# Per-sample channel mixing with residual on one Trainium2 core: storing 8 KB runs from column-tiled products

## The chip, the cores and the metric

One core of one Trainium2 chip runs the kernel. The metric is device time in microseconds (us), the median of three runs: 170.1 us (170.06 to 170.24). TensorE is the matrix engine (PE in the rows, its weight loads PEld), VectorE is DVE, ScalarE is ACT, GpSimd is POOL, SyncE is SP. SBUF is the on-chip memory of 128 partitions, PSUM the accumulator memory with 8 banks of 512 fp32 values a partition. DMA engines carry data between HBM and SBUF.

## The reference

All values are fp32. `x` is 128 samples of 64 channels by 1024 positions (33.5 MB), and the output has the same size. A small network turns each sample's 128 condition values into 8 softmax weights, which mix 8 sets of 64x64 matrices and biases:

```python
h = gelu(embedding @ W0 + b0)
h = gelu(h @ W1 + b1)
att = softmax((h @ W2 + b2), axis=-1)            # 128 x 8
agg_w = einsum('bk,koi->boi', att, weight)       # 128 x 64 x 64
agg_b = att @ bias_k
return x + einsum('boi,bih->boh', agg_w, x) + agg_b[:, :, None]
```

## The kernel before

The core works on 32 tiles of 1 MB. A tile is two pairs of samples; a pair lies as 128 partitions (2 samples x 64 channels) by 1024 positions. SP loads tiles into `ring` (20 slots), at most four in flight, since each of four semaphores is waited for before it is used again (`load`, lines 118 to 135). From tile 20 on a load also waits until the slot's earlier tile has been stored.

ACT first issues the nine small transfers of the network's weights. The network runs once on all engines, in lines 263 to 280 on TensorE. Then TensorE mixes the matrices: 32 matmuls of 8 rows by 128 columns (line 292), whose results VectorE (line 239) and ACT (line 191) copy to `mixed`. For every pair POOL copies the two samples' 64x64 matrices from `mixed` onto the diagonal of one of four 128x128 blocks (`stage`, line 149).

The product loop (line 307) multiplies each pair's block with its tile half in two matmuls of 512 columns. An fp32 matmul shows as two weight loads and two matmul records. VectorE adds bias and residual, reading the `ring` slot and writing the sum back into it (line 248). ACT stores a tile from the same slot (`store`, line 195), so one slot holds a tile from its load to the end of its store. The loops of SP, ACT, VectorE and TensorE are hardware loops, each in its own order; semaphores tie them together.

Of the kernel before, what the change touches and what calls it, by code (L numbers as in the profile page):

```python
# [5 lines left out]
def cond_resid_kernel(nc, x, cond, w0, b0, w1, b1, w2, b2, weight, bias_k, out):  # L6

    fp32 = mybir.dt.float32
    ALU = mybir.AluOpType
    ACT = mybir.ActivationFunctionType
    AX = mybir.AxisListType
# [8 lines left out]
    PPT = 2  # L26
    TW = PPT * H
    TILES = PAIRS // PPT
    SEMS = 4
    SLOTS = 20  # L30
    BODIES = TILES // SEMS
    RING_BODIES = SLOTS // SEMS
    PPB = SEMS * PPT
    ACC = NB // HB
    OPB = BANK // B
    GROUPS = C // 2 // OPB
    assert GROUPS == NB and ACC * HB == NB and SLOTS % SEMS == 0 and TILES % SEMS == 0
    assert B == P == cond.shape[1] == w0.shape[1] == w1.shape[1]


    x_tiles = x.rearrange("(t c s) i h -> t (s i) c h", c=PPT, s=2)
    out_tiles = out.rearrange("(t c s) i h -> t (s i) c h", c=PPT, s=2)

    ctx = ExitStack()
    with ctx:
# [5 lines left out]

        ring = sb("ring", [P, SLOTS * TW])
        wsets = sb("wsets", [K, C // 2, P])
        mixed = sb("mixed", [P, C // 2, 2, PAIRS])
        blocks = sb("blocks", [P, ACC, P])
# [8 lines left out]
        identity = sb("identity", [P, P])  # L64
        cond_t = sb("cond_t", [P, B])
# [16 lines left out]
        cond_ps, h1_ps, h2_ps = bank(7, B), bank(6, B), bank(5, B)  # L82
        logits_ps, att_ps, bias_ps = bank(4, K), psum[0:K, 3 * BANK:3 * BANK + B], psum[0:C, 7 * BANK:7 * BANK + B]
# [3 lines left out]
        x_in = [sem(f"x_in{k}") for k in range(SEMS)]  # L87
        stored = [sem(f"stored{k}") for k in range(SEMS)]
        identity_zeroed, identity_ready = sem("identity_zeroed"), sem("identity_ready")
        ones_ready, blocks_zeroed = sem("ones_ready"), sem("blocks_zeroed")  # L90
# [14 lines left out]
        def slot_columns(slot):  # L105

            return bass.ds(slot * TW, TW)

        def mixed_quarters(g):

            for r in range(2):
                for s in range(2):
                    yield (mixed[s * C:(s + 1) * C, g * OPB:(g + 1) * OPB, r, :],
                           bank(g, BANK)[r * C:(r + 1) * C, :].rearrange("p (o s n) -> p o s n", s=2, n=PAIRS)
                           [:, :, s, :])

        @block.sync
        def _(sp):
            def load(tile, slot, k):
                sp.dma_start(ring[:, slot_columns(slot)].rearrange("p (c h) -> p c h", c=PPT),  # L120
                             x_tiles[bass.ds(tile, 1)].rearrange("t p c h -> (t p) c h")).then_inc(x_in[k], 16)

            for k in range(SEMS):
                load(k, k, k)

            with sp.Fori(1, RING_BODIES) as j:
                for k in range(SEMS):
                    sp.wait_ge(x_in[k], 16 * j)
                    load(SEMS * j + k, SEMS * j + k, k)

            with sp.Fori(RING_BODIES, BODIES) as j:
                for k in range(SEMS):
                    sp.wait_ge(x_in[k], 16 * j)
                    sp.wait_ge(stored[k], 16 * (j - (RING_BODIES - 1)))
                    load(SEMS * j + k, SEMS * (j - RING_BODIES) + k, k)

        @block.gpsimd
        def _(pool):
# [4 lines left out]
            nc.gpsimd.memset(blocks[:], 0.0).then_inc(blocks_zeroed, 1)  # L143

            def stage(pair, a):

                for s in range(2):
                    rows = slice(s * C, (s + 1) * C)
                    last = nc.gpsimd.tensor_copy(blocks[rows, a, s * C:(s + 1) * C],  # L149
                                                 mixed[rows, :, :, bass.ds(pair, 1)].rearrange("p o r n -> p (o r n)"))  # L150
                last.then_inc(staged, 1)


            pool.wait_ge(blocks_zeroed, 1)
            pool.wait_ge(copied_even, GROUPS // 2)
            pool.wait_ge(copied_odd, GROUPS // 2)
            for a in range(ACC):
                stage(a, a)
            with pool.Fori(0, PAIRS // ACC - 1) as j:
                for a in range(ACC):  # L160
                    pool.wait_ge(multiplied, ACC * j + a + 1)
                    stage(ACC * j + ACC + a, a)

        @block.scalar
        def _(act):

# [20 lines left out]

            for g in range(1, GROUPS, 2):
                act.wait_ge(bank_mixed, g + 1)
                for to, source in mixed_quarters(g):  # L190
                    last = nc.scalar.copy(to, source)  # L191
                last.then_inc(copied_odd, 1)
# [149 lines left out]
```

## Time and profile before

| what | value |
|---|---|
| median of three runs | 170.1 us (170.06 to 170.24) |
| profiled execution, first to last instruction | 168.4 us |
| TensorE busy | 132.3 us (79%) |
| VectorE busy | 90.7 us (54%) |
| ACT busy | 9.3 us (6%) |
| POOL busy | 37.6 us (22%) |
| moved by DMA | 67.48 MB, mean 401 GB/s |

The profile gives no time of its own for the profiled execution beyond the span; the median of the runs is 1.7 us above it. Busy shares are averages over stages: the network (to 17 us), the mixing (to 33 us), the products (33.7 to 146.4 us) and the last stores. The DMA row of the profile tells how full the 16 DMA engines were in each of 40 slices, the GB/s row what they moved.

### The profile page before, as it was taken

Reading aid. Unit: us, or ns where it says so; the run is one execution under the profiler, and the core shown is the slowest. Engines: PE = TensorE matmul, PEld = TensorE weight load, DVE = VectorE, ACT = ScalarE, POOL = GpSimd, SP = SyncE. Lnnn points to the kernel's source line nnn. Section 1 sums busy time; section 2 is a strip of 40 time slices with the busy share of each in tenths; the row PEclk is TensorE's granted clock in tenths of the full one; section 3 lists DMA queues with packets and bytes.
Section 4 is the critical chain, followed back from the end, with each engine's and each line's share of the span. In section 5 each row is a group of like instructions: output and inputs, shape, how many; then the busy total and the mean of one; then the engine's idle time right before and its main releaser. Section 6 shows DMA issues by size and latency. Waiting matters only on the chain.

```text
span 168.4 us, 1865 instructions
## 1 busy us (share of the span) xinstructions
PE 132.3 (79%) x336; PEld 66.8 (40%) x336; DVE 90.7 (54%) x88; ACT 9.3 (6%) x22; POOL 37.6 (22%) x135
## 2 busy tenths in 40 slices
PE   0264999499999999999999999999999999700000
PEld 0133999344444444444444444444444444200000
DVE  0001544406767777776767677777767676710000
ACT  0331055300000000000000000000000000000000
POOL 2000000142323242323333232423233331000000
PEclk9999999999999999999999999999999999995555
DMA  5999999999999999999999999999999999999994
GB/s 166 406 257 387 409 407 413 410 406 413 413 420 414 420 420 421 419 421 419 422 422 419 421 420 420 421 421 417 422 420 419 419 420 420 420 420 420 420 421 179
DMA packets 18025, 67.48 MB, mean 401 GB/s; under 512 B 1244, under 2 KB 1630, under 8 KB 18014
## 3 DMA queue, kind: packets, MB, share of 16 engines
q1 hardware_dynamic: 8704, 33.56, 50.3%
q10 hardware_dynamic: 9318, 33.89, 49.4%
q8 instruction: 1, 0.02, 0.0%
q14 instruction: 2, 0.02, 0.0%
HBM read 33.89 MB, written 33.55 MB: 401 GB/s over the span
## 4 chain that ended last, share of the span: by engine, by line
PE 77%; DMA 6%; ACTq 2%; DVE 1%; ACT 1%; issue 1%; POOL 0%; DVEq 0%; POOLq 0%
PE psum L307 67%; PE psum L292 8%; DMA b_sb<-in_L_cond_b_dram 6%; ACT mixed L191 1%; DVE ring L248 1%; PE psum L285 0%; PE psum L275 0%; ACTq L169 0%; POOL blocks L149 0%; PE psum L277 0%; ACTq L168 0%; ACTq L167 0%; ACTq L171 0%; PE psum L280 0%; ACT exps L185 0%
## 5 line engine op out<-in xcount | busy, mean ns | idle before, releaser
L307 PE MATMUL psum<-ring,blocks 128*128 (+1 forms) x256 | 112.7, 603 | 2.5 <-POOL blocks L149 2.5
L248 DVE SCALAR_TENSOR_TENSOR ring<-psum,bias_mixed,ring 128x1024 f32 x64 | 82.2, 1284 | 34.4 <-PE psum L307 34.4
L307 PEld LDWEIGHTS psum<-ring,blocks 128*128 128x128 f32 x256 | 49.5, 194 | 65.1 <-issue 65.1
L149 POOL COPY blocks<-mixed 64x64 f32 (+1 forms) x128 | 36.5, 285 | 101.9 <-PE psum L307 68.1
L292 PE MATMUL psum<-att_t,wsets 8*128 8x128 f32 x64 | 14.0, 419 | 0.0
L292 PEld LDWEIGHTS psum<-att_t,wsets 8*128 8x128 f32 x64 | 13.7, 327 | 0.3 <-issue 0.3
L239 DVE COPY mixed<-psum 64x256 f32<-64x256 f32 x16 | 6.8, 422 | 6.8 <-PE psum L292 6.6
L191 ACT COPY mixed<-psum 64x256 f32<-64x256 f32 x16 | 5.9, 366 | 11.6 <-PE psum L292 11.4
L221 DVE TENSOR_REDUCE neg_max<-psum 128x1 f32<-128x8 f32 x1 | 0.2, 166 | 9.0 <-PE psum L277 9.0
L263 PE MATMUL psum<-identity,cond_sb 128*128 128x128 f32 x1 | 0.5, 473 | 5.0 <-DMA cond_sb<-in_cond_dram 5.0
L267 PE MATMUL psum<-ones,b_sb 1*128 1x128 f32 x2 | 0.8, 496 | 2.6 <-DMA b_sb<-in_L_cond_b_dram 2.6
L218 DVE COPY cond_t<-psum 128x128 f32<-128x128 f32 x1 | 0.3, 292 | 4.5 <-PE psum L263 4.5
L275 PE MATMUL psum<-b_sb,ones 1*128 1x8 f32 x2 | 0.6, 368 | 2.3 <-DMA b_sb<-in_L_cond_b_dram 2.3
L263 PEld LDWEIGHTS psum<-identity,cond_sb 128*128 128x128 f32 x1 | 0.2, 183 | 5.0 <-DMA cond_sb<-in_cond_dram 5.0
L267 PEld LDWEIGHTS psum<-ones,b_sb 1*128 1x128 f32 x2 | 0.5, 305 | 2.9 <-DMA b_sb<-in_L_cond_b_dram 2.9
L180 ACT ACT_TABLE_LOAD x1 | 1.3, 1283 | 4.7 <-issue 4.7
L275 PEld LDWEIGHTS psum<-b_sb,ones 1*128 1x128 f32 x2 | 0.5, 308 | 2.6 <-DMA b_sb<-in_L_cond_b_dram 2.6
L185 ACT ACT_TABLE_LOAD x1 | 1.3, 1283 | 0.0
L280 PE MATMUL psum<-identity,att 128*8 128x128 f32 x1 | 0.4, 375 | 1.1 <-DVE att L226 1.1
L271 PE MATMUL psum<-ones,b_sb 1*128 1x128 f32 x2 | 0.8, 496 | 0.3 <-DMA b_sb<-in_L_cond_b_dram 0.3
L285 PE MATMUL psum<-att_t,bias_sets 8*64 8x128 f32 x2 | 0.7, 443 | 0.4 <-DVE att_t L229 0.4
L233 DVE COPY bias_mixed<-psum 64x64 f32<-64x64 f32 x2 | 0.4, 216 | 0.8 <-PE psum L285 0.8
(24 smaller groups left out, 7.8 us busy)
## 6 DMA issues: line engine op xcount, KB each, us to landing
ring<-in_x_dram SPq DMA_DIRECT2D x32, 1024.0 KB, 14.2
out_dram<-ring ACTq DMA_DIRECT2D x32, 1024.0 KB, 13.6
w_sb<-in_L_cond_W_dram ACTq DMA_DIRECT2D x2, 64.0 KB
wsets<-in_L_cond_weight_dram ACTq DMA_DIRECT2D x1, 128.0 KB
cond_sb<-in_cond_dram ACTq DMA_DIRECT2D x1, 64.0 KB, 4.2
b_sb<-in_L_cond_b_dram ACTq DMA_DIRECT2D x2, 0.5 KB
w_sb<-in_L_cond_W_dram ACTq DMA_DIRECT2D x1, 4.0 KB
b_sb<-in_L_cond_b_dram ACTq DMA_DIRECT2D x1, 0.0 KB
```

Source lines behind the costliest of these rows:

```text
L149: last = nc.gpsimd.tensor_copy(blocks[rows, a, s * C:(s + 1) * C], mixed[rows, :, :, bass.ds(pair, 1)].rearrange("p o r n -> p (o r n)"))
L180: nc.scalar.activation(h1_t[:], h1_ps, ACT.Gelu).then_inc(h1_ready, 1)
L185: nc.scalar.activation(exps[:], logits_ps, ACT.Exp, bias=neg_max[:], accum_out=exp_sum[:]).then_inc(exps_ready, 1)
L191: last = nc.scalar.copy(to, source)
L239: last = nc.vector.tensor_copy(to, source)
L248: nc.vector.scalar_tensor_tensor(out=columns, in0=psum[:, a * H:(a + 1) * H], scalar=bias_mixed[:, bass.ds(PPB * j + n, 1)], in1=columns, ...
L263: nc.tensor.transpose(cond_ps, cond_sb[:], identity[:]).then_inc(cond_turned, 1)
L267: nc.tensor.matmul(h1_ps, b0_sb[:], ones[:], start=True, stop=False)
L271: nc.tensor.matmul(h2_ps, b1_sb[:], ones[:], start=True, stop=False)
L275: nc.tensor.matmul(logits_ps, ones[:], b2_sb[:], start=True, stop=False)
L292: last = nc.tensor.matmul(psum[:, o * B:(o + 1) * B], wsets[:, o, :], columns, start=True, stop=True)
L307: last = nc.tensor.matmul(psum[:, (a * HB + b) * BANK:(a * HB + b + 1) * BANK], blocks[:, a, :], ring[:, bass.ds(first_column + n * H + b ...
```

## The change

*Tiles.* A tile is still four samples. The input tile keeps its layout. The output tile is now laid out so that partition (t, q) holds the two neighbouring output channels 2q and 2q+1 of sample t: 8 KB that are contiguous in HBM. Loads go to `ring_in` (12 slots), stores come from `ring_out` (7 slots).

*Products.* For each tile and each parity r of the channels, two samples' pair c fills 64 of the 128 output partitions. So a product is a matmul with 64 weight columns, and the pairs c = 0 and 1 write the lower and the upper half of the same bank.

*Weights.* `blocks` keeps all 64 pairs' matrices resident; POOL only zeroes them once. They are mixed by 8 matmuls of 32 rows and 512 columns, and 8 more (`unfold` x `eyes`) add 1 on the diagonal, which is the residual. VectorE and ACT copy the banks straight into `blocks`. `weight` is loaded as 128 partitions of 1 KB.

*Additions.* VectorE adds the bias for r = 0, ACT for r = 1, and ACT then stores the tile. All loops are written out.

```diff
-    x_tiles = x.rearrange("(t c s) i h -> t (s i) c h", c=PPT, s=2)
-    out_tiles = out.rearrange("(t c s) i h -> t (s i) c h", c=PPT, s=2)
+    x_quads = x.rearrange("(g c s) i h -> g (s i) c h", c=2, s=2)
+    out_quads = out.rearrange("(g t) (q r) h -> g (t q) (r h)", t=T, r=2)
...
-        ring = sb("ring", [P, SLOTS * TW])
+        ring_in = sb("ring_in", [P, IN_SLOTS, 2, H])
+        ring_out = sb("ring_out", [P, OUT_SLOTS, 2, H])
+        blocks = sb("blocks", [P, PAIRS, 2, P // 2])
...
+            for g in range(QUADS):
+                if g >= IN_SLOTS:
+                    sp.wait_ge(multiplied[1], g - IN_SLOTS + 1)
+                sp.dma_start(ring_in[:, g % IN_SLOTS, :, :], x_quads[g]).then_inc(x_in[g % IN_SLOTS], 16)
...
-            act.dma_start(wsets[:].rearrange("k o m -> k (o m)"),
-                          weight.rearrange("k o i a -> k (o i a)")).then_inc(wsets_in, 16)
+            act.dma_start(wsets[:].rearrange("p u m -> p (u m)"),
+                          weight.rearrange("k (g o) i a -> g k (o i a)", g=TR * TG)).then_inc(wsets_in, 16)
...
+            for g in range(QUADS):
+                act.wait_ge(multiplied[1], g + 1)
+                if g >= OUT_SLOTS:
+                    act.wait_ge(stored[g % OUT_SLOTS], 16 * (g // OUT_SLOTS))
+                nc.scalar.activation(ring_out[:, g % OUT_SLOTS, 1, :], out_bank(g, 1), ACT.Identity,
+                                     bias=bias_mixed[:, 1, g:g + 1]).then_inc(added[1], 1)
+                act.wait_ge(added[0], g + 1)
+                act.wait_ge(added[1], g + 1)
+                act.dma_start(out_quads[g], ring_out[:, g % OUT_SLOTS, :, :].rearrange("p r h -> p (r h)")
+                              ).then_inc(stored[g % OUT_SLOTS], 16)
...
+            for g in range(QUADS):
+                dve.wait_ge(multiplied[0], g + 1)
+                if g >= OUT_SLOTS:
+                    dve.wait_ge(stored[g % OUT_SLOTS], 16 * (g // OUT_SLOTS))
+                nc.vector.tensor_scalar(ring_out[:, g % OUT_SLOTS, 0, :], out_bank(g, 0), bias_mixed[:, 0, g:g + 1],
+                                        None, ALU.add).then_inc(added[0], 1)
...
+            def mix(u):
+                for t in range(TR):
+                    rows = slice(t * Q, (t + 1) * Q)
+                    nc.tensor.matmul(bank(2 * t + u, BANK), wsets[rows, u, :],
+                                     att_blocks[rows, :, :, :].rearrange("p g s n -> p (g s n)"),
+                                     start=True, stop=False)
+                for t in range(TR):
+                    rows = slice(t * Q, (t + 1) * Q)
+                    nc.tensor.matmul(bank(2 * t + u, BANK).rearrange("p (g b) -> p g b", g=TG),
+                                     unfold[rows, :, :, :].rearrange("p r q a -> p (r q a)"),
+                                     eyes[rows, t * 2 * TG:(t + 1) * 2 * TG].rearrange("p (g u) -> p u g", u=2)
+                                     [:, u, :].unsqueeze(2).to_broadcast([Q, TG, B]),
+                                     start=False, stop=True).then_inc(bank_mixed, 1)
...
+            for g in range(QUADS):
+                pe.wait_ge(x_in[g % IN_SLOTS], 16 * (g // IN_SLOTS + 1))
+                for r in range(2):
+                    if g >= 2:
+                        pe.wait_ge(added[r], g - 1)
+                    for b in range(HB):
+                        for c in range(2):
+                            last = nc.tensor.matmul(out_bank(g, r)[c * C:(c + 1) * C, b * BANK:(b + 1) * BANK],
+                                                    blocks[:, 2 * g + c, r, :],
+                                                    ring_in[:, g % IN_SLOTS, c, b * BANK:(b + 1) * BANK],
+                                                    start=True, stop=True)
+                    last.then_inc(multiplied[r], 1)
```

SP, which had four loads in flight and waited for loads and stores (lines 120 to 135), now issues twelve loads at once; each of the other 20 waits for `multiplied[1]`, the second half of the product that frees its slot.

On VectorE, between the transposed condition and the softmax, before:

```order
L218 COPY cond_t<-psum 128x128 [waits cond_turned]
L221 TENSOR_REDUCE neg_max<-psum 128x1 [waits logits_ready]
L224 RECIPROCAL inv_sum<-exp_sum 128x1 [waits exps_ready]
L226 TENSOR_SCALAR att<-exps,inv_sum 128x8 [waits inv_ready]
L229 COPY att_t<-psum 8x128 [waits att_turned]
L233 COPY bias_mixed<-psum 64x64 [waits bias_summed]
L233 COPY bias_mixed<-psum 64x64
L239 COPY mixed<-psum 64x4x64 [waits bank_mixed]
```

and now:

```order
L189 COPY cond_t<-psum 128x128 [waits cond_turned]
L193 COPY unfold<-eyes 128x32 [waits unfold_zeroed,eyes_ready]
L193 COPY unfold<-eyes 128x32
L197 COPY bias_wide<-bias_sets 8x128 [waits bias_sets_in]
L197 COPY bias_wide<-bias_sets 8x128
L202 TENSOR_REDUCE neg_max<-psum 128x1 [waits logits_ready]
L205 RECIPROCAL inv_sum<-exp_sum 128x1 [waits exps_ready]
L207 TENSOR_SCALAR att<-exps,inv_sum 128x128 [waits inv_ready]
L213 TENSOR_TENSOR att_blocks<-psum,group_mask 128x4x64 [waits att_turned,mask_ready]
L213 TENSOR_TENSOR att_blocks<-psum,group_mask 128x4x64
L218 COPY att_t<-psum 8x128
L223 COPY bias_mixed<-psum 32x64 [waits bias_summed]
```

A wait for `bias_sets` and four small copies stand ahead of the row maximum, and two masked products between the transpose and the copies.

On TensorE, from the mixing into the products, before:

```order
L285 MATMUL psum<-att_t,bias_sets 64x128 [waits bias_sets_in,att_copied]
L292 MATMUL psum<-att_t,wsets 128x128 [waits wsets_in]
L292 MATMUL psum<-att_t,wsets 128x128 x27
L292 MATMUL psum<-att_t,wsets 128x128 [waits bias_ready]
L292 MATMUL psum<-att_t,wsets 128x128 x3
L307 MATMUL psum<-ring,blocks 128x512 [waits staged,x_in0]
L307 MATMUL psum<-ring,blocks 128x512
L307 MATMUL psum<-ring,blocks 128x512 [waits staged]
L307 MATMUL psum<-ring,blocks 128x512
L307 MATMUL psum<-ring,blocks 128x512 [waits staged,x_in1]
L307 MATMUL psum<-ring,blocks 128x512
```

and now:

```order
L269 MATMUL psum<-att_blocks,wsets 128x512 [waits att_blocked,unfold_ready,wsets_in]
L269 MATMUL psum<-att_blocks,wsets 128x512 x3
L274 MATMUL psum<-eyes,unfold 128x512 x4
L288 MATMUL psum<-att_t,bias_wide 128x128 [waits bias_widened,att_copied]
L288 MATMUL psum<-att_t,bias_wide 128x128
L269 MATMUL psum<-att_blocks,wsets 128x512 [waits bias_ready]
L269 MATMUL psum<-att_blocks,wsets 128x512 x3
L274 MATMUL psum<-eyes,unfold 128x512 x4
L304 MATMUL psum<-ring_in,blocks 64x512 [waits copied_high,x_in0,copied_low,blocks_zeroed]
L304 MATMUL psum<-ring_in,blocks 64x512 x7
L304 MATMUL psum<-ring_in,blocks 64x512 [waits x_in1]
L304 MATMUL psum<-ring_in,blocks 64x512 x7
L304 MATMUL psum<-ring_in,blocks 64x512 [waits added0,x_in2]
```

The mixing has become wide matmuls in two halves with the bias product between them, and a tile's eight matmuls of 64 columns wait for a semaphore of their own slot.

## Rows read from the trace of the kernel before

**Rows 1.** busy time, clock, DMA share and GB/s of stretches, core 0.
```profile
core 0: us, PE busy (x) PEld busy (x) DVE busy (x) ACT busy (x) POOL busy (x), PEclk, DMA share, GB/s
3.00:9.00 6.00, 1.47 (x4) 0.95 (x5) 0.29 (x1) 1.28 (x1) 0.00 (x0) 1.00 1.04 406
10.00:13.00 3.00, 1.36 (x4) 0.84 (x4) 0.00 (x0) 1.56 (x2) 0.00 (x0) 1.00 1.06 189
14.00:30.00 16.00, 14.52 (x67) 13.78 (x67) 6.75 (x20) 4.76 (x14) 0.00 (x0) 1.00 1.03 409
...
60.00:100.00 40.00, 40.00 (x95) 17.76 (x94) 29.82 (x24) 0.00 (x0) 13.13 (x46) 1.00 1.03 421
130.00:146.00 16.00, 16.00 (x39) 6.94 (x37) 12.10 (x10) 0.00 (x0) 3.42 (x12) 1.00 1.02 420
150.00:165.00 15.00, 0.00 (x0) 0.00 (x0) 0.00 (x0) 0.00 (x0) 0.00 (x0) 0.55 1.03 421
```

**Rows 2.** the chain that ended last, page, section 4.
```profile
PE 77%; DMA 6%; ACTq 2%; DVE 1%; ACT 1%; issue 1%; POOL 0%; DVEq 0%; POOLq 0%
```

**Rows 3.** DMA packets of the whole span, page.
```profile
DMA packets 18025, 67.48 MB, mean 401 GB/s; under 512 B 1244, under 2 KB 1630, under 8 KB 18014
```

**Rows 4.** TensorE groups by form (busy us, mean ns), then the products by stretch.
```profile
L307 PE MATMUL psum<-ring,blocks 128*128 (+1 forms) x256 | 112.7, 603 | 2.5 <-POOL blocks L149 2.5
...
L292 PE MATMUL psum<-att_t,wsets 8*128 8x128 f32 x64 | 14.0, 419 | 0.0
...
33.70:38.90 5.20, 5.20 (x6) 2.15 (x7) 1.00 1.03 410
...
60.00:100.00 40.00, 40.00 (x95) 17.76 (x94) 1.00 1.03 421
```

**Rows 5.** waits of SP's queue: total us, times, longest.
```profile
SPq L134 <- DMA out_dram<-ring: 21.8, 9, 2.5
```

**Rows 6.** DMA queues from 60 to 100 us: packets, MB, share of 16 engines.
```profile
q1 hardware_dynamic: 2182, 8.41, 51.3%
q10 hardware_dynamic: 2189, 8.41, 51.3%
```

**Rows 7.** the same from 8 to 10 us.
```profile
q1 hardware_dynamic: 194, 0.73, 92.5%
q10 hardware_dynamic: 193, 0.03, 8.7%
```

**Rows 8.** pieces of the chain in order: start us, us, what.
```profile
3.57 10.02 DMA b_sb<-in_L_cond_b_dram
...
17.29 13.96 PE psum L292 x64
```

**Rows 9.** other groups by line: busy us, mean ns, idle before.
```profile
L248 DVE SCALAR_TENSOR_TENSOR ring<-psum,bias_mixed,ring 128x1024 f32 x64 | 82.2, 1284 | 34.4 <-PE psum L307 34.4
...
L149 POOL COPY blocks<-mixed 64x64 f32 (+1 forms) x128 | 36.5, 285 | 101.9 <-PE psum L307 68.1
...
L239 DVE COPY mixed<-psum 64x256 f32<-64x256 f32 x16 | 6.8, 422 | 6.8 <-PE psum L292 6.6
L191 ACT COPY mixed<-psum 64x256 f32<-64x256 f32 x16 | 5.9, 366 | 11.6 <-PE psum L292 11.4
```

**Rows 10.** timeline at the first products: start us, us, engine.
```profile
33.70 12.69 PE L307 MATMUL psum<-ring,blocks 128*128 128x512 f32 x23 [2.46 <-POOL blocks L149]
...
41.43 3.90 ACTq L195 DMA_DIRECT2D out_dram<-ring  x2
```

**Rows 11.** DMA queues from 147 to 160 us.
```profile
DMA packets 1417, 5.47 MB, mean 421 GB/s; under 512 B 82, under 2 KB 82, under 8 KB 1417
...
q10 hardware_dynamic: 1417, 5.47, 102.4%
```

More of the change, by code:

```diff
@@ L117, in _, with out_bank @@
+        def out_bank(g, r):
+            return psum[:, ((g % 2) * 2 + r) * H:((g % 2) * 2 + r + 1) * H]
         @block.sync
         def _(sp):
[L119 to L129, printed above, removed]
@@ L142, in _ @@
                                     pattern=[[-1, P]], channel_multiplier=1).then_inc(identity_ready, 1)
[L143 to L162, printed above, removed]
+            nc.gpsimd.memset(unfold[:], 0.0).then_inc(unfold_zeroed, 1)
+            pool.wait_ge(unfold_zeroed, 1)
+            for s in range(2):
+                if s:
+                    pool.wait_ge(blocks_zeroed, s)
+                nc.gpsimd.memset(blocks[s * C:(s + 1) * C, :, :, (1 - s) * Q:(2 - s) * Q], 0.0).then_inc(blocks_zeroed, 1)
         @block.scalar
@@ L231, in _ @@
+            last.then_inc(att_blocked, 1)
+            nc.vector.tensor_copy(att_t[:], att_ps[0:K, :]).then_inc(att_copied, 1)
             dve.wait_ge(bias_summed, 1)
[L232 to L233 removed]
+            for t in range(T):
+                rows = slice(t * Q, (t + 1) * Q)
+                last = nc.vector.tensor_copy(bias_mixed[rows, :, :],
+                                             bias_ps[rows, :, :].rearrange("p r (g t) -> p t r g", t=T)[:, t, :, :])
@@ L252, in _ @@
-            dve.wait_ge(bias_ready, 1)
-            with dve.Fori(0, RING_BODIES) as j:
-                body(j, j * (PPB * H))
-            with dve.Fori(RING_BODIES, BODIES) as j:
-                body(j, (j - RING_BODIES) * (PPB * H))
+            for u in range(2):
+                for t in range(TR // 2):
+                    dve.wait_ge(bank_mixed, u * TR + t + 1)
+                    for to, source in block_quarters(t, u):
+                        last = nc.vector.tensor_copy(to, source)
+                    last.then_inc(copied_low, 1)
@@ L279, in _ @@
             pe.wait_ge(att_ready, 1)
-            nc.tensor.transpose(att_ps, att[:], identity[:]).then_inc(att_turned, 1)
-            columns = att_t[:].rearrange("k s n -> k (s n)")
-            pe.wait_ge(att_copied, 1)
-            pe.wait_ge(bias_sets_in, 16)
-            nc.tensor.matmul(bias_ps, bias_sets[:], columns, start=True, stop=True).then_inc(bias_summed, 1)
-            pe.wait_ge(wsets_in, 16)
-            for g in range(GROUPS):
-                if g == NB - 1:
-                    pe.wait_ge(bias_ready, 1)
-                for o in range(g * OPB, (g + 1) * OPB):
-                    last = nc.tensor.matmul(psum[:, o * B:(o + 1) * B], wsets[:, o, :], columns,
-                                            start=True, stop=True)
-                last.then_inc(bank_mixed, 1)
@@ new lines, in _ @@
+            pe.wait_ge(wsets_in, 16)
+            pe.wait_ge(unfold_ready, 1)
+            pe.wait_ge(att_blocked, 1)
+            mix(0)
+            pe.wait_ge(att_copied, 1)
+            pe.wait_ge(bias_widened, 1)
+            for r in range(2):
+                last = nc.tensor.matmul(bias_ps[:, r, :], bias_wide[:, r, :, :].rearrange("k t q -> k (t q)"), att_t[:],
+                                        start=True, stop=True)
+            last.then_inc(bias_summed, 1)
+            pe.wait_ge(bias_ready, 1)
```

169 lines of the change are left out of this document (73 added, 96 removed).

## The prediction

> **What bounds the kernel now.** I read the busy time by stretch first [rows 1]. From 60 to 100 us TensorE is busy all 40.00 us, VectorE 29.82 us, and the DMA engines show a share of 1.03 at 421 GB/s. The chain of waits gives TensorE 77% of the span [rows 2], but that chain stops at 147.8 us with the last addition, and for the 20 us after it only stores run, at 421 GB/s with no other engine busy [rows 1]. So the kernel moves 67.48 MB at 401 GB/s on average [rows 3] and its transfers hardly pause between 2 and 168 us. TensorE has 256 records of products in 112.7 us; without the first 6, which took 5.2 us, 250 in 107.5 us, 430 ns each, four for a pair of batches and eight for a tile of 1 MB [rows 4]: 3.44 us. A tile needs one load and one store, 2.1 MB, 5.0 us at 421 GB/s. **The DMA engines are the bound**; a ring of 20 tiles in place is what lets TensorE run 113 us in one piece while they are never short of work. SP's waits for stores are 21.8 us in 9 waits, late, when stores are queued anyway [rows 5]. So the question for each edit is whether it shortens the DMA work or opens a gap in it.
>
> **The change part by part.** *Store packets.* Every tile is stored as 128 runs of 8 KB, where it was 256 of 4 KB. In 60 to 100 us two queues show 51.3% each, 102.6% together [rows 6]: packet records overlap by 2.6%, about 4 ns of a 4 KB packet (4096 bytes at 421/16 = 26.3 GB/s are 155.7 ns). A packet of mean 155 bytes (0.03 MB in 193) takes 14.4 ns (8.7% of 32 engine-us over 193) [rows 7]; less 5.9 ns for its bytes that leaves 8.5 ns fixed, less the overlap some 4.4 ns. The change drops 4096 packets, 256 an engine: at least nothing, at most 256 x 8.5 = 2.2 us, and I take 1.1 us.
>
> The Trainium skill (DMA: Bandwidth & Descriptors, "Why small descriptors are slow") speaks of a fixed cost of some 3 cycles a packet, which at its 850 MHz would be an estimate of 0.9 us here; the sum does not use it.
>
> *Weight load.* `weight` arrives now as 8 rows of 16 KB, afterwards as 128 rows of 1 KB. From 10 to 13 us the DMA engines are "busy" (1.06) and move 189 GB/s, where 3 to 9 us has 406 [rows 1]. That is (406 - 189) x 3 us = 0.65 MB, 1.6 us of DMA work lost. I take it that eight engines write into eight neighbouring partitions and hold up the loads; with 128 rows it goes. Bounds: 0 to 1.6 us; taken 1.6 us.
>
> *The way to the first product.* The last small transfer lands at 13.59 us [rows 8], in the hole; without it, at about 11.5 us. But VectorE now waits for `bias_sets` (the last transfer in ACT's queue) before it takes the row maximum, and behind that wait stand the softmax and all else; it lands near 13.6 us, two copies of 0.2 us follow. The wider `att` (128 columns), its transpose and two masked products of 256 elements (0.42 us each, as the L239 copies [rows 9]) cost 1.2 us more. The mixing starts at 16.9 us, now 17.29 [rows 8].
>
> *Mixing.* Now 64 records in 14.0 us [rows 4]. Afterwards 16 matmuls of 512 columns, 32 records, on row groups of 32. Spacing of a 512-column record: 6 in 5.2 us, 867 ns, at the start of the product loop, 430 ns later [rows 4]. The granted clock's column says 1.00 for both; the spacing says that the first are at the lower level (1.2 GHz) and the later at the upper (2.4 GHz), and the rise came 5.2 us after the products began. A matmul's two records must follow each other, but the second can run beside the first of the next row group, so four-plus-four matmuls take 9 spacings if groups overlap, 16 if not. The row between the ends: 9 x 0.86 = 7.7 us a half at the low level, 3.9 at the high. With the rise 5.2 us after 16.9, the first half ends at 23.4; bias product (0.7) and four small VectorE copies (0.9) bring 25.2; VectorE then has 16 copies of 0.422 us in a row, 6.8 us, and is the last: 32.0 us. If the clock stays low: 16.9 + 7.7 + 1.8 + 7.7 = 34.1 and four ACT copies [rows 9]: 35.8 us. With no overlap and a low clock 47 us. I take 32.0, as the rise in the rows came with 512-column matmuls. The first store then needs 3.44 us of products (6.0 if the clock is low then), ACT's pass and a queue delay.
>
> *Resident weights.* POOL's 128 copies [rows 9] are gone; they hid under TensorE. Its two zeroings (4096 elements each; 512 took 0.5 us, so 4 us each) end near 11 us, hidden. The passes out of PSUM are split: VectorE 1.28 us and ACT about the same for a tile, under the 3.44.
>
> *Rings.* Twelve input tiles instead of 20. SP issues them at once, then load 12 waits for the second half of the first product. Twelve loads at 409 GB/s take 12 x 2.56 = 30.8 us; with start 1.9 and small transfers 1.2 the ring is full at 33.9. The first product ends at 32.0 + 3.44 = 35.4, its slot's load moves bytes 1.1 us later, at 36.5 to 37.4 with the store behind it. **A hole of about 3 us** opens where before there was none (first store issued 41.43 [rows 10], the DMA share at 1.03 throughout [rows 1]).
>
> *Sharing.* In 60 to 100 us the queues sent 2182 and 2189 packets, and in 8 to 10 us, where one queue's packets were 25 times smaller, 194 and 193 [rows 6, 7]. So an engine alternates by packet, not by byte, and the 16 KB weight rows went as single packets in this trace (18014 of 18025 are under 8 KB, 11 are not [rows 3]). An 8 KB store packet (306 ns) then gets twice the bytes of a 4 KB load packet (155 ns): a load takes 16 x 461 = 7.4 us, a store 3.7 us, and TensorE at 3.44 us keeps the store queue full. The lead of 12 tiles is used up at 1/3.7 - 1/7.4 = 0.135 a us: after 88 us, near 125 us, with 24 tiles done. The last 8 tiles go at 5 us each with no lead, and the last load comes late. After it stand 3.44 (product) + 1.1 (ACT) + 1.5 (issue) + 2.46 (store), of which other stores cover about 3.9: **4 us idle at the end**. Before, stores alone ran for 20 us [rows 1, 11] and covered all that.
>
> The Trainium skill (DMA: Bandwidth & Descriptors, "Queues, rings and completion order") says that each engine takes whole packets of several descriptors in turn. If a packet were filled to a size rather than be one run, the shares would stay equal and the last gap vanish; that is the faster rival below.
>
> **Sum.** From 37.4 us: 20 loads x 2.49 and 32 stores x 2.46 = 128.5 us gives 165.9; + 4.0 idle at the end, + 0.5 for the landing, + 1.9 for the engine that runs behind the mean (of now: last store's bytes should end at 166.0 by tile times, the last landing closes 168.4). That is a span of 172.3 us against 168.4, and with the 1.7 us between the profiled span and the median of 170.1: **174.0 us**. As terms against now: - 1.1 packets, - 1.6 weight hole (it only fills the ring sooner, so the start hole takes it back), - 0.4 as five loads fewer run alone (2.56 instead of 2.49), + 3.5 start hole, + 4.0 at the end: + 4.4, within 0.5 of the 3.9 of the forward sum, which I keep.
>
> **Rivals.**
> 1. *Clock stays low through the mixing* (and through the first products). For: the 14 us of mixing now ran at the low level throughout (218 ns for 128 columns). Against: those matmuls had 8 rows and 128 columns. Then the first product ends at 35.8 + 6.0 = 41.8, 6.4 us later: 180.4 us. If row groups do not overlap either, up to 192.
> 2. *Column halves do not run beside each other.* A tile is 16 records of 64 columns of weights instead of 8 of 128. I have counted two at a time, 3.44 us. No row of before has two column groups. One after the other: 6.88 us a tile, 32 x 6.88 = 220 us from 32 to 252, + 5 + 3.6: 261 us. In between, it decides above 4.2 us a tile; at 4.3 the time is about 185.
> 3. *Faster: shares stay equal.* If a store of 8 KB runs gets no more than half, the lead of inputs lasts, stores end the kernel alone and the 4 us at the end vanish: 169.5 to 170; with the mixing 2.6 us sooner (29.4) also the start hole shrinks: 167.0 us. For: it is all that the byte count asks. Against: rows 6 and 7. It decides from the point at which a store takes under 4.5 us in mid kernel.
>
> The Trainium skill (TensorEngine Tiling (Array Packing), "Key Properties") has tiles that "operate independently", which speaks against rival 2; no row here shows it.
>
> **Numbers.** Forecast (172 to 177): 0.38. Rival 1 with its worse form: 0.24. Rival 2: 0.13 (0.09 of it the full 261). Rival 3: 0.25, of which 0.20 faster by over 0.2% (under 169.8; 0.2% is about what can be told from no change) and 0.03 within. Faster 0.20, same 0.03, slower 0.77. Range: 168 to 187; the full form of rival 2 and the fastest of rival 3 lie outside. The forecast's own range is 171 to 178.
>
> **What would show it.** Right: the GB/s of the 40 slices drops at 33 to 38 us; TensorE's product loop begins near 32; in mid kernel the store queue moves twice the load queue's bytes at equal packet counts; loads still move bytes at 155 us, where now none do [rows 11], and TensorE ends near 165 (now 146.4). Wrong: equal bytes of both queues, stores alone for the last 20 us, product loop from 35 or later, or eight pairs of TensorE records of 64 columns at 860 ns a pair. The hole at 10 to 13 us should be gone in every case.

## The result and the profile after

The changed kernel takes 174.64 us (median of 4 runs, 173.82 to 176.09) against 170.08 us in the same session: ratio 1.0276, 95% interval 1.025 to 1.0303. It is slower, by 4.6 us; the forecast was 174.0 us. The profiled execution spans 173.0 us, against 168.4. Runs over 1.5% above the fastest of their kernel (e2, e6, e7 and b1 have some) count in a median and not in a ratio, so in e6 the median alone says 1.8% where the ratio says 1.2%.

The page of the changed kernel, with busy time, the 40 slices (here 4.33 us each) and the chain of waits:

```profile
span 173.0 us, 1478 instructions
...
PE 131.3 (76%) x562; PEld 45.8 (26%) x562; DVE 57.1 (33%) x66; ACT 48.4 (28%) x54; POOL 7.9 (5%) x9
...
PEclk9999999579999999999999999879969999999995
...
GB/s 162 408 370 409 409 409 409 401 15 351 347 423 425 425 422 429 417 427 419 428 421 424 424 423 425 425 424 429 420 423 419 424 420 422 425 425 425 397 263 242
DMA packets 14060, 67.53 MB, mean 390 GB/s; under 512 B 1252, under 2 KB 1766, under 8 KB 9958
...
DMA 52%; PE 34%; DVE 7%; ACTq 2%; ACT 1%; issue 1%; SPq 0%; DVEq 0%
```

The GB/s row has one deep hole in slice 9 (15 GB/s) and a shoulder in the last two (263 and 242). The chain is now 52% DMA; in the kernel before it was 77% TensorE [rows 2]. Stores of 8 KB really are single packets: 14060 packets where there were 18025 [rows 3], and 4102 of them of 8 KB or more, for 4096 runs of 8 KB.

Where the time went is read from the kernel's GB/s by stretch. First the kernel before, then the changed one (busy us and records of each engine, granted clock, DMA share, GB/s):

```profile
32.00:44.00 12.00, 10.30 (x18) 4.47 (x19) 4.30 (x4) 0.75 (x3) 4.37 (x16) 1.00 1.03 410
44.00:100.00 56.00, 56.00 (x132) 24.83 (x131) 41.92 (x33) 0.00 (x0) 18.41 (x65) 1.00 1.03 420
100.00:150.00 50.00, 46.38 (x109) 20.20 (x107) 35.95 (x28) 0.00 (x0) 13.68 (x48) 1.00 1.02 420
150.00:168.37 18.37, 0.00 (x0) 0.00 (x0) 0.00 (x0) 0.00 (x0) 0.00 (x0) 0.54 0.89 366
```

```profile
10.00:13.00 3.00, 2.44 (x8) 1.88 (x8) 0.00 (x0) 1.55 (x2) 0.00 (x0) 1.00 1.04 375
...
32.00:44.00 12.00, 11.94 (x46) 4.19 (x48) 3.52 (x3) 2.23 (x2) 0.00 (x0) 0.82 0.61 241
44.00:100.00 56.00, 56.00 (x264) 20.09 (x262) 20.86 (x17) 18.11 (x17) 0.00 (x0) 1.00 1.02 418
100.00:150.00 50.00, 35.49 (x144) 10.21 (x140) 11.55 (x9) 10.83 (x10) 0.00 (x0) 0.93 1.02 424
150.00:173.05 23.05, 14.40 (x64) 4.33 (x64) 5.13 (x4) 4.45 (x4) 0.00 (x0) 0.92 0.85 353
```

Taking 424 GB/s (the changed kernel's steady rate) as full, a stretch of length L at g GB/s lacks L x (1 - g/424). In that count the change costs 5.2 - 0.4 = 4.8 us from 32 to 44 us, gives back 1.7 (189 GB/s [rows 1]) - 0.35 = 1.3 us from 10 to 13 us and 0.2 us from 44 to 150 us, and costs 3.8 - 2.5 = 1.3 us from 150 us on. The sum is 4.6 us, the difference of the spans. The one large item is the start. It reaches a little past 44 us: in the stretch from 44 to 60 us the changed kernel still runs at 405 GB/s, where the kernel before has 419.

The start in order of time (start us, duration us, engine). VectorE's last copies release the products. The first half of the first product is done when VectorE starts at 35.85, the second half when ACT starts at 37.96:

```profile
16.78 2.09 PE L269 MATMUL psum<-att_blocks,wsets 32*128 32x512 f32 x8 [1.01 <-DVE att_blocks L213]
18.61 1.96 PE L274 MATMUL psum<-eyes,unfold 32*128 32x512 f32 x8
...
22.37 9.59 DVE L231 COPY blocks<-psum 64x256 f32<-64x256 f32 x16
...
26.29 4.73 ACT L162 COPY blocks<-psum 64x256 f32<-64x256 f32 x8 [0.89 <-PE psum L274]
...
32.06 13.53 PE L304 MATMUL psum<-ring_in,blocks 128*64 128x512 f32 x52 [5.87 <-DVE blocks L231]
...
35.85 1.28 DVE L239 TENSOR_SCALAR ring_out<-psum,bias_mixed 128x1024 f32<-128x1024 f32 x1 [3.89 <-PE psum L304]
...
37.96 1.11 ACT L170 ACTIVATE ring_out<-psum,bias_mixed 128x1024 f32<-128x1024 f32 x1 [6.93 <-PE psum L304]
...
39.16 0.38 ACTq L174 DMA_DIRECT2D out_dram<-ring_out  x1
```

The stretches before the products and in the first of them (busy us, granted clock, DMA share, GB/s), and two weight loads of the first product:

```profile
16.80:26.30 9.50, 8.38 (x36) 3.56 (x36) 4.73 (x12) 4.67 (x9) 0.00 (x0) 1.00 1.02 408
26.30:32.00 5.70, 0.00 (x0) 0.00 (x0) 5.50 (x10) 4.63 (x8) 0.00 (x0) 0.79 1.03 413
32.00:36.40 4.40, 4.34 (x12) 1.43 (x14) 0.55 (x1) 0.00 (x0) 0.00 (x0) 0.50 0.61 241
```

```profile
34.64 0.26 PEld L304 LDWEIGHTS psum<-ring_in,blocks 128*64 128x64 f32 x2 [0.59 <-issue]
...
37.25 0.15 PEld L304 LDWEIGHTS psum<-ring_in,blocks 128*64 128x64 f32 x2 [0.28 <-issue]
```

TensorE did nothing for 5.7 us before the products, and its granted clock is 0.50 in their first 4.4 us. The spacing says the same: a load and the idle time ahead of it make 0.85 us in the first pairs of records (lower level, 1.2 GHz) and 0.43 us from 36.8 us on (upper level, 2.4 GHz). In the mixing the records are 0.85 us apart too, from 16.8 to 26.3 us, although the row says 1.00 there; by the spacing the clock was low before the idle stretch as well. The first product took 5.8 us, not 3.4. The load into its slot was issued at 37.89 us and moved bytes from 38.9 us on; the loads before it had moved nearly all their bytes by 34.6 us and the last at 35.4.

The sharing, from 60 to 100 us (packets, MB, share of 16 engines):

```profile
q10 hardware_dynamic: 1517, 11.05, 65.6%
q1 hardware_dynamic: 1515, 5.85, 35.8%
```

1517 and 1515 packets, 11.05 and 5.85 MB, where the kernel before moved 8.41 MB on each [rows 6]. And from 147 to 160 us, when before no load was left [rows 11]:

```profile
q1 hardware_dynamic: 792, 3.05, 57.2%
q10 hardware_dynamic: 346, 2.48, 45.2%
```

TensorE waits for tiles from 104 us on, first for 0.4 us and then for up to 3.4 (start, duration, and in brackets the wait ahead of it):

```profile
110.59 5.35 PE L304 MATMUL psum<-ring_in,blocks 128*64 128x512 f32 x16 [3.42 <-DMA ring_in<-in_x_dram]
117.65 3.65 PE L304 MATMUL psum<-ring_in,blocks 128*64 128x512 f32 x16 [1.71 <-DMA ring_in<-in_x_dram]
```

### The profile page after: what moved, and what is told of

Read it like the earlier page. It is cut to its first block, busy times and chain, and to the rows that moved or that the text cites. A ratio compares the mean times of both kernels' runs of the same rounds, so it can differ in the third digit from the quotient of the medians.

```text
span 173.0 us, 1478 instructions
## 1 busy us (share of the span) xinstructions
PE 131.3 (76%) x562; PEld 45.8 (26%) x562; DVE 57.1 (33%) x66; ACT 48.4 (28%) x54; POOL 7.9 (5%) x9
## 2 busy tenths in 40 slices
DMA packets 14060, 67.53 MB, mean 390 GB/s; under 512 B 1252, under 2 KB 1766, under 8 KB 9958
## 4 chain that ended last, share of the span: by engine, by line
DMA 52%; PE 34%; DVE 7%; ACTq 2%; ACT 1%; issue 1%; SPq 0%; DVEq 0%
DMA ring_in<-in_x_dram 47%; PE psum L304 31%; DVE blocks L231 5%; DMA bias_sets<-in_L_cond_bias_k_dram 5%; PE psum L269 1%; PE psum L274 1%; ACT ring_out L170 1%; DVE bias_mixed L223 1%; PE psum L288 0%; DVE att_blocks L213 0%; ACTq L145 0%; ACTq L140 0%; ACTq L139 0%; PE psum L263 0%; ACTq L138 0%
## 5 line engine op out<-in xcount | busy, mean ns | idle before, releaser
L304 PE MATMUL psum<-ring_in,blocks 128*64 128x512 f32 x512 | 117.8, 618 | 23.3 <-DMA ring_in<-in_x_dram 17.3
L239 DVE TENSOR_SCALAR ring_out<-psum,bias_mixed 128x1024 f32<-128x1024 f32 x32 | 41.1, 1283 | 93.9 <-PE psum L304 93.9
L304 PEld LDWEIGHTS psum<-ring_in,blocks 128*64 128x64 f32 x512 | 38.8, 142 | 103.0 <-issue 76.2
L170 ACT ACTIVATE ring_out<-psum,bias_mixed 128x1024 f32<-128x1024 f32 x32 | 35.6, 1113 | 101.8 <-PE psum L304 101.8
L162 ACT COPY blocks<-psum 64x256 f32<-64x256 f32 x16 | 9.3, 581 | 7.0 <-PE psum L274 6.8
L231 DVE COPY blocks<-psum 64x256 f32<-64x256 f32 x16 | 9.3, 583 | 0.3
L134 POOL MEMSET blocks<- 64x4096 f32 x2 | 7.0, 3506 | 0.1
L269 PE MATMUL psum<-att_blocks,wsets 32*128 32x512 f32 x16 | 4.2, 1135 | 2.0 <-DVE bias_mixed L223 1.0
L274 PE MATMUL psum<-eyes,unfold 32*128 32x512 f32 x16 | 3.9, 1056 | 0.0
L193 DVE COPY unfold<-eyes 128x32 f32<-128x32 f32 x2 | 3.1, 3054 | 0.0
```

What stands on the lines that cost most here:

```text
L134: nc.gpsimd.memset(blocks[s * C:(s + 1) * C, :, :, (1 - s) * Q:(2 - s) * Q], 0.0).then_inc(blocks_zeroed, 1)
L170: nc.scalar.activation(ring_out[:, g % OUT_SLOTS, 1, :], out_bank(g, 1), ACT.Identity, bias=bias_mixed[:, 1, g:g + 1]).then_inc(added[1], 1)
L193: last = nc.vector.tensor_copy(unfold[:, r, :, r], eyes[:])
L231: last = nc.vector.tensor_copy(to, source)
L239: nc.vector.tensor_scalar(ring_out[:, g % OUT_SLOTS, 0, :], out_bank(g, 0), bias_mixed[:, 0, g:g + 1], None, ALU.add).then_inc(added[0], 1)
L269: nc.tensor.matmul(bank(2 * t + u, BANK), wsets[rows, u, :], att_blocks[rows, :, :, :].rearrange("p g s n -> p (g s n)"), start=True, stop ...
```

## The experiments

Times are compared by the ratio to the kernel before, run in the same session on the same chip. The changed kernel itself (1.0276) was not run again in the sessions of the experiments, so that runs are set against it by these ratios.

### The sharing: stores cut back to 4 KB (e1_4k)

```diff
-        ring_out = sb("ring_out", [P, OUT_SLOTS, 2, H])
+        ring_out = sb("ring_out", [P, OUT_SLOTS, 2, H + 8])
...
-    out_quads = out.rearrange("(g t) (q r) h -> g (t q) (r h)", t=T, r=2)
+    out_quads = out.rearrange("(g t) (q r) h -> g (t q) r h", t=T, r=2)
```

> The changed kernel, its stores cut back into runs of 4 KB (rows of ring_out padded by 32 bytes, so that nothing joins them); all else as it is. Theory (an engine alternates by packet, so 8 KB store packets starve the loads): in mid kernel both queues move equal bytes (8.4 MB each from 60 to 100 us), TensorE is no longer short of tiles after 104 us, stores alone end the kernel, the 4 us of idle at the end vanish, the packet gain of 1 us is lost: 171.5 us against 174.6. Rival (the late loads come from the ring of 12, not from the sharing): no change beyond +1 us, 175.6.

Measured: 174.34 us, ratio 1.0242 (1.0225 to 1.0259), some 0.3% below the changed kernel, not 1.8%, and the two intervals overlap. The mechanism came out as expected, the size did not. Queues of this kernel from 60 to 100 us, and its last stretches:

```profile
q10 hardware_dynamic: 2171, 8.37, 51.1%
q1 hardware_dynamic: 2166, 8.35, 50.9%
```

```profile
32.00:44.00 12.00, 11.86 (x50) 4.35 (x52) 3.90 (x4) 2.23 (x2) 0.00 (x0) 0.88 0.71 263
44.00:100.00 56.00, 55.22 (x260) 19.70 (x257) 19.26 (x15) 16.72 (x15) 0.00 (x0) 1.00 1.02 414
100.00:150.00 50.00, 40.50 (x178) 12.91 (x176) 15.19 (x12) 13.37 (x12) 0.00 (x0) 1.00 1.03 421
150.00:171.83 21.83, 6.94 (x34) 2.47 (x30) 2.79 (x3) 3.34 (x3) 0.00 (x0) 0.76 0.93 380
```

Shares are equal again and the stores end the kernel alone. But from 150 us on it still lacks 2.3 us against the 3.8 of the 8 KB form, so the sharing costs 1.5 us at the end, and the 4 KB packets lose 0.9 us of that between 44 and 150 us (1.7 against 0.8). The profiled execution also has a hole at the start that is 0.6 us smaller (263 against 241 GB/s). The edit touches nothing ahead of the first store, so I do not count that. My term of 4 us for the end was too large, and the rival, that the ring of 12 is what counts, has most of the time on its side. The same two amounts stand in the two other pairs of kernels that differ in the store form alone: at the end 1.5 us fewer lacking in e3 than in e2 and 2 us fewer in b2 than in b1, and 0.8 us more from 60 to 150 us in both.

### The ring: 14 and 5 slots (e2_rings), and both edits (e3_both)

```diff
-    IN_SLOTS = 12
-    OUT_SLOTS = 7
+    IN_SLOTS = 14
+    OUT_SLOTS = 5
```

> The changed kernel with 14 input slots and 5 output slots instead of 12 and 7. Theory (the hole from 34 to 39 us is the full input ring): ring full at 39.1 us, after the first product at 37.9, so the hole goes: 4.8 us of DMA time come back at the start, the sharing and the end stay as they are; 170 us. Rival (five output slots choke ACT and VectorE): the product loop waits for stores in mid kernel and the gain is under 2 us.

Measured: 169.75 us, ratio 0.9965 (0.994 to 0.999).

```profile
32.00:44.00 12.00, 11.90 (x48) 4.21 (x50) 3.85 (x3) 2.23 (x2) 0.00 (x0) 1.00 1.03 398
44.00:100.00 56.00, 56.00 (x264) 20.23 (x262) 20.54 (x16) 18.61 (x17) 0.00 (x0) 1.00 1.02 423
100.00:150.00 50.00, 37.37 (x158) 11.54 (x153) 12.84 (x10) 10.36 (x10) 0.00 (x0) 0.93 1.02 425
150.00:167.44 17.44, 10.88 (x50) 3.19 (x48) 3.85 (x3) 4.46 (x4) 0.00 (x0) 0.93 0.82 342
```

The hole is gone: 398 GB/s from 32 to 44 us where the changed kernel has 241. Two slots moved from the output to the input ring give back 3.1%, some 5 us, more than the whole loss. In the profiled spans it is 5.6 us: some 4.4 from 32 to 44 us, 0.8 from 44 to 150 and 0.5 at the end. The first product was slow here too (its pairs of records 0.85 us apart until 35 us, its slot's load issued at 37.41), so that the ring alone closed the hole. VectorE waited 12.3 us for stores in 5 waits; that cost nothing that the GB/s show.

> Both edits together: 14 and 5 slots, stores of 4 KB runs. Theory: the two gaps are independent, so both go: 171.5 - 4.8 = 166.7 us, below the kernel before (170.1). If the two share a cause the sum is less, 169 or more.

Measured: 169.0 us, ratio 0.9923 (0.9904 to 0.9942). The two gains add up (0.4% from the stores after 3.1% from the ring, the intervals of e2 and e3 just touching), but the second is again a fraction of the 3 us expected. From 60 to 100 us the queues moved 8.37 and 8.39 MB.

### The weight load by itself, in the kernel before (e5_before_wide)

```diff
...
-            act.dma_start(wsets[:].rearrange("k o m -> k (o m)"),
-                          weight.rearrange("k o i a -> k (o i a)")).then_inc(wsets_in, 16)
+            act.dma_start(wide[:], weight.rearrange("k (g o) i a -> g k (o i a)", g=16)).then_inc(wsets_in, 16)
...
```

The weights land in a tile that nothing reads; `wsets` is only zeroed, so that the mixed matrices are zero and the output is not the reference's. Every other transfer, and the instructions of the products, are as in the kernel before.

> The kernel before, with the mixing weights loaded as 128 rows of 1 KB into a tile of their own; wsets itself is only zeroed, so the mixed matrices are zero and the output is not the reference's. Theory (the rows of 16 KB into eight partitions hold up the loads from 10 to 13 us, and the kernel is bound by its DMA work): GB/s in 10 to 13 us goes from 189 to about 375 and the time falls by 1.4 us, to 168.7. Rival (the hole comes from the many small packets before it): no change, 170.1.

Measured: 168.62 us, ratio 0.99 (0.9884 to 0.9917), 1.7 us faster. From 10 to 13 us:

```profile
10.00:13.00 3.00, 2.47 (x8) 1.83 (x8) 0.00 (x1) 1.56 (x2) 0.00 (x0) 1.00 1.04 369
```

369 GB/s, against 189 before [rows 1]: 1.3 us fewer lacking there, and 0.2 us fewer at the end. So the layout of one transfer of 128 KB cost up to 1.7 us. In the changed kernel this gain only let a ring that is too small fill sooner, while the slot was freed no sooner; that it was swallowed in this way follows from those times, and no run takes it alone.

### The way to the first product

*VectorE's wait for `bias_sets` (e4_softmax).* The wait and its two copies stand behind the softmax:

```diff
-            dve.wait_ge(bias_sets_in, 16)          # ahead of the row maximum
...
             nc.vector.tensor_scalar(att[:], ...).then_inc(att_ready, 1)
+            dve.wait_ge(bias_sets_in, 16)
...
```

> The changed kernel with VectorE's wait for bias_sets and its two copies moved from ahead of the row maximum to behind the softmax. Theory (the wait is on the path to the first product): the softmax starts at about 13.0 instead of 14.2 us, the product loop about 1.1 us earlier, and the start hole is 1.1 us shorter: 173.5 us against 174.6. Rival (the wsets transfer or the table load is next in line): under 0.3 us.

Measured: 174.04 us, ratio 1.0238 (1.0214 to 1.0262), 0.4% below the changed kernel (the intervals just overlap). TensorE from the mixing to the first product:

```profile
20.43 1.14 PE L269 MATMUL psum<-att_blocks,wsets 32*128 32x512 f32 x8 [1.02 <-DVE bias_mixed L223]
...
30.11 6.35 PE L304 MATMUL psum<-ring_in,blocks 128*64 128x512 f32 x16 [7.68 <-DVE blocks L231]
```

The products began at 30.11 us instead of 32.06. Here the second half of the mixing ran at the upper level (records 0.43 us apart), and after 7.7 us without work the first product still took 6.35 us, at the lower: the clock fell while TensorE was idle. The slot's load was issued at 36.49 instead of 37.89; with 267 GB/s from 32 to 44 us only 0.7 us less is lacking. The profiled execution was the slowest of the five (175.59 us); from 150 us on it ran at 319 GB/s and lacked 5.9 us instead of 3.8, so the earlier start did not clearly reach the end. Why the end lacks more is open.

*TensorE kept busy (e6_busy).*

```diff
+            pe.wait_ge(copied_high, 2)
+            pe.wait_ge(x_in[0], 16)
+            for _ in range(6):
+                nc.tensor.matmul(bank(4, BANK), identity[:], ring_in[:, 0, 0, 0:BANK], start=True, stop=True)
             pe.wait_ge(copied_low, TR)
```

> The changed kernel with six more 128x512 matmuls between the mixing and the products, into a bank that is overwritten later. Theory (the clock fell in TensorE's idle 26.3 to 32.1 us, and the first product ran at the lower level): the granted clock stays at the upper level through the first product, which takes 3.4 instead of 5.8 us; the start hole is 2.4 us shorter: 172.3 us. Rival (the fall has another cause): clock row and time as in the changed kernel, 174.6.

Measured: 173.28 us, ratio 1.0116 (1.0073 to 1.0158; its times scatter from 171.57 to 174.28, so the interval leaves the size open).

```profile
26.30:32.00 5.70, 5.70 (x12) 2.62 (x12) 5.54 (x10) 4.71 (x8) 0.00 (x0) 1.00 1.03 411
32.00:36.40 4.40, 4.40 (x20) 1.34 (x20) 1.46 (x2) 0.00 (x0) 0.00 (x0) 1.00 0.62 245
```

The clock row is 1.00 in both stretches, 0.79 and 0.50 in the changed kernel. The records of the six matmuls were 0.85 us apart at first and 0.43 from 28.8 us on, and the first product took 3.7 us. The six matmuls ran over by 0.65 us, so its slot's load was issued at 36.41 instead of 37.89, and the hole lacks 3.9 instead of 5.2 us. The slow first product belongs to TensorE's idle stretch: with work in it the clock rose before the products began.

*The order of the copies (e7_order).*

```diff
-                           .rearrange("p n (g u) -> p u g n", u=2)[:, u, :, :],
+                           .rearrange("p n (g u) -> p u n g", u=2)[:, u, :, :],
...
-                           .rearrange("p (g s n) -> p s g n", s=2, n=PAIRS)[:, s, :, :])
+                           .rearrange("p (g s n) -> p s n g", s=2, n=PAIRS)[:, s, :, :])
```

> The changed kernel with its copies into blocks walked sample pair by sample pair: the inner run is 4 values at a step of 8 bytes, the outer step 512 bytes; the same elements. Theory (the copies take 583 ns instead of 422 because each value is written 512 bytes from the last): the copies take near 422 ns, VectorE's 16 end 2.5 us earlier, and the hole is 2.5 us shorter: 172.1 us. Rival (the cost is one of short runs whichever way): 583 ns or more, time 174.6 or above.

Measured: 172.87 us, ratio 1.0132 (1.0106 to 1.0157). The copies' groups (busy us, mean ns), changed kernel first, then this one:

```profile
L162 ACT COPY blocks<-psum 64x256 f32<-64x256 f32 x16 | 9.3, 581 | 7.0 <-PE psum L274 6.8
L231 DVE COPY blocks<-psum 64x256 f32<-64x256 f32 x16 | 9.3, 583 | 0.3
```

```profile
L162 ACT COPY blocks<-psum 64x256 f32<-64x256 f32 x16 | 5.9, 369 | 6.9 <-PE psum L274 6.7
...
L231 DVE COPY blocks<-psum 64x256 f32<-64x256 f32 x16 | 6.8, 423 | 0.3
```

The same 256 elements take 423 instead of 583 ns on VectorE and 369 instead of 581 ns on ACT when only the order in which they are walked changes. Both sides of the copy are walked in the new order: writes to SBUF step 8 bytes within four elements where each stepped 512, while reads from PSUM step 512 bytes where they stepped 4. The gain came in spite of the wider reads; the two sides were not tried apart. The products began at 29.33, 2.7 us earlier, and by the ratios the time fell by 1.4% of 170, 2.4 us.

### Early start with either store form (b1_early, b2_early_4k, b4_early_split)

All three have the edits of e4 and e7 and the rings of 12 and 7. b2 has the 4 KB stores of e1; b4 stores by tile number:

```diff
...
+                if g < SPLIT:                      # SPLIT = 21
+                    for r in range(2):
+                        act.dma_start(out_halves[g][:, r, :], ring_out[:, g % OUT_SLOTS, r, :]
+                                      ).then_inc(stored[g % OUT_SLOTS], 16)
...
```

> The changed kernel with both cuts on the way to the first product (VectorE's wait for bias_sets behind the softmax, copies into blocks walked pair by pair), rings 12 and 7, stores of 8 KB runs. Theory: the product loop begins at 27.4, the first product ends by 33.2, and the ring, full at 33.9, hardly stands: all of the 4.8 us start hole goes, the idle at the end stays: 169.8 us.

Measured: 171.64 us, ratio 1.0066 (1.0039 to 1.0094). I had expected 169.8. From 32 to 44 us, and the end:

```profile
32.00:44.00 12.00, 12.00 (x56) 4.28 (x54) 4.80 (x4) 3.34 (x3) 0.00 (x0) 0.97 0.94 348
...
150.00:169.54 19.54, 13.60 (x58) 4.09 (x54) 5.13 (x4) 4.45 (x4) 0.00 (x0) 0.85 0.81 337
```

The products began at 27.87 and the hole shrank from 5.2 to 2.2 us, but did not close: after the first freed slot the next comes a whole product later (3.4 us), while one load takes 2.5 us, and the first store has not begun. While the ring is full, the DMA engines go at TensorE's pace until stores flow. The first product was slow again (its pairs 0.85 us apart until 32.2 us), and the end lacks 4.0 us, as in the changed kernel.

> The same with stores of 4 KB runs. Theory: with the start hole gone, what is left of the sharing shows alone: stores end the kernel at full rate, 1.6 us less idle at the end, 1.1 us more for twice the packets; 169.3 us, within 1 us of the 8 KB form. If the idle at the end had cost the 4 us of my prediction it would be 166.9.

Measured: 170.65 us, ratio 1.0044 (1.0019 to 1.0069), 0.2% below b1 with overlapping intervals; 169.3 was expected. The sharing is worth about the same as in e1 and e3: small, and nowhere near 4 us.

> The same, with tiles 0 to 20 stored as two transfers of 4 KB runs each and tiles 21 to 31 in one of 8 KB runs. Theory (8 KB packets hurt only while loads are still due): equal shares until the loads are in, half the packets after it; 168.6 us, below the kernel before and both other forms. Rival (the second transfer's issue on ACT costs what it saves): 169.3 or more.

Measured: 170.81 us, ratio 1.0034 (0.9997 to 1.0071); 168.6 was expected. The split form is no better than 4 KB throughout within what the times tell. From 147 to 160 us it moved 427 GB/s against 420 in b2, but a gain of 0.4 us, which is what half the packets of eleven stores would give, does not show in the time.

### Both causes of the hole mended (f1_13_6, f2_13_6_split)

Rings of 13 and 6, both cuts on the way to the first product; stores of 4 KB (f1) or split as in b4 (f2).

> Early start (both cuts), rings of 13 and 6, stores of 4 KB runs. Theory: the ring is full at 36.4, the first product ends by 33.3, so the DMA engines lose under 1 us between 32 and 44 us, and the end is as in the kernel before: span 166.7, 168.4 us, faster than the kernel before by 1%. Rival (6 output slots hold TensorE back so that it ends last): span 167.5 or more, as with 14 and 5.

Measured: 168.39 us, ratio 0.9899 (0.9833 to 0.9965), as expected. Its stretches:

```profile
10.00:13.00 3.00, 2.40 (x8) 1.76 (x8) 0.01 (x1) 1.56 (x2) 0.00 (x0) 1.00 1.04 387
...
32.00:44.00 12.00, 12.00 (x58) 4.30 (x56) 4.49 (x4) 3.50 (x4) 0.00 (x0) 0.99 1.03 413
...
150.00:166.37 16.37, 5.90 (x28) 2.07 (x24) 2.57 (x2) 2.41 (x3) 0.00 (x0) 0.76 0.91 373
```

413 GB/s from 32 to 44 us, and the end lacks 2.0 us, less than the kernel before. This version is 1% faster than the kernel before, by an interval of 0.3 to 1.7%. What it has over it is the weight load (1.4 us) and a little at the end (0.5 us). But e5, the kernel before with nothing but the weight load changed, stands at 0.99 too: with its holes mended, the column-tiled form with resident matrices is as fast as the old form with the same weight load, and no run shows a gain from it.

> The same rings and early start, tiles 0 to 20 stored in runs of 4 KB, 21 to 31 in runs of 8 KB. Theory: 11 tiles x 8 packets x 4.4 ns = 0.4 us below the form with 4 KB only: 168.0 us. Rival (ACT's second issue costs it): the same or above it.

Measured: 168.58 us, ratio 0.9892 (0.9831 to 0.9954): the same as f1. Nothing here shows a net gain from 8 KB packets; f2 against f1 tries them in the last eleven stores only.

## Why the prediction came out, point by point

*The bound.* Right. TensorE's 430 ns a record held, here as 190 records, in pairs, in the 40.00 us from 60 us on. The edits that moved the time clearly (e2, e5, e6, e7, b1, f1) moved gaps in the DMA work with it.

*The column halves (rival 2).* Run beside each other, as assumed: a tile's 16 records take 3.43 us (issues of successive loads at 41.32, 44.75 and 48.19 us in steady state). The Trainium skill's sentence that tiles operate independently (TensorEngine Tiling (Array Packing), "Key Properties") agrees with that.

*The hole at the start.* The mechanism was right and the size too small: 4.8 us net, forecast 3.5. The step that failed is the clock. I had it rise in the mixing, at 22.1 us, and stay high. By the spacing of the records it was low through both halves of the mixing, and low again in the first product, which took 5.8 us instead of 3.44. So the condition of rival 1 was met whole. It cost only 2.4 us, as the mixing was short at the lower level too. e6 shows that work in the idle stretch brings the first product to 3.7 us. In e4 and e7 the mixing did reach the upper level, and after 7.7 and 5.1 us without work the first product ran at the lower one all the same.

*The start of the products at 32.0 us.* Measured 32.06, but by luck, from two errors that cancel. All four row groups of the mixing ran beside each other, so a half took 3.8 us at the lower level (16.78 to 20.57 us) where I had 6.5 with a rise of the clock and 7.7 without, and the bias was ready at 22.3 instead of 25.2 us. And the 16 copies took 583 ns each, 9.3 us, where I had taken the 422 ns of other copies. e7 shows the cause.

*The sharing by packet.* Right to the count: 1517 and 1515 packets. TensorE ran short of tiles from 104 us on, where I had 125. The time that it costs was mis-sized: 4.0 us in the sum (its own four items give 8.5 - 3.9 = 4.6), 1.3 us against the kernel before in the count of missing bytes, 1.5 us against e1, and 0.9 of that comes back as fewer packets. I had added the 4 us to the full 1.9 us by which the slowest DMA engine lags at the end of the kernel before. A likely reason for the miss is that this lag is also a lack of work in the other engines, so that a gap at the end replaces it rather than comes on top; no run tries that.

*The weight load.* Right: 1.6 us forecast, 1.3 by the bytes and 1.7 us by e5. That the start absorbed it, as forecast, is worked out and not tried. That eight neighbouring partitions are what holds the loads up was my assumption, and stays one.

*Packets.* 1.1 us forecast, 0.9 us between e1 and the changed kernel from 44 to 150 us. The Trainium skill's fixed cost a packet (DMA: Bandwidth & Descriptors, "Why small descriptors are slow"), an estimate of 0.9 us over all stores, is borne out in size. Against the kernel before only 0.2 us of it is left in that stretch, as the end of the start hole (44 to 60 us) takes 0.5.

*Rival 3 (equal shares).* It did not happen: each run of 8 KB was a packet of its own. And e1, which makes it happen, shows that it would have made the kernel only some 0.3% faster, 0.6 us; the rival's 169.5 us rested on the same mis-sized term.

*The sum.* The 174.0 us came out close to 174.64 by luck: the misses of its terms cancel. The end was 2.7 us too large. Against it the start was 1.3 us too small, the packets gave 0.2 instead of 1.1 us against the kernel before, the weight hole 1.3 instead of 1.6, and the 0.4 us for fewer loads alone does not show in the count. The direction and the hole in the ring were forecast for the right reason; that the number fits to 0.4% says nothing more.

## What to carry to other kernels

When transfers are the bound, count each edit by the gap that it opens in them: here an input ring two slots too small for the time to the first product cost more than every other part of the change together, and one slot was enough (f1) once the first product came 4.5 us sooner. Then try the parts of a large change one by one: the one small part that pays here, the layout of a 128 KB load, gives the kernel before the same 1% by itself. Write a ring's size against two times, the moment it is full and the moment its first slot is free, and take the second with the clock that an engine has after it waited. Larger packets on one queue took bandwidth from the other queue in proportion; here that cost 0.2 to 0.4% of the time, net of what fewer packets give back.

## What the runs showed of the hardware

- DMA engines alternate between queues by packet, and a run of 8 KB is one packet: 1517 and 1515 packets with 11.05 and 5.85 MB. With runs of 4 KB, 8.37 and 8.35 MB.
- A transfer of 8 rows of 16 KB into eight neighbouring partitions held all loads to 189 GB/s for 3 us; as 128 rows of 1 KB, 369 GB/s. Which port or buffer it fills was not tried.
- Four fp32 matmuls on four row groups (32 rows, 128 columns of weights, 512 moved) with two records each take 2.09 us together at the lower clock level (records 0.85 us apart) and 1.14 us at the upper (0.43 us apart, e4), little more than the two records of one.
- A copy of 256 elements from PSUM to SBUF takes VectorE 160 and ACT 212 ns longer when each element is written 512 bytes from the last (and read 4 bytes from it) than when four are written 8 bytes apart (and read 512 bytes apart).
- TensorE's granted clock was 0.79 over an idle stretch of 5.7 us and 0.50 after it; with matmuls in that stretch the row says 1.00. The row and the spacing of records do not always agree: it says 1.00 for the mixing (0.85 us apart), and also for the first product of e2 (0.85 us apart until 35 us). It also fell in the stretches where TensorE waited for tiles (0.93 over 100 to 150 us), which cost nothing there.
